# Hat functions of a deformable convolution in PSUM, and one test for far offsets

## The diff under test

Of the four hats of a row, `XP` (relu of dx) and `YM` (relu of -dy) are still written to SBUF; relu(-dx) and relu(dy) are written in place over the offsets in PSUM (`of_x`, `of_y`). VectorE's product `prod_p` and the difference with it are written to PSUM too, over relu(-dx). VectorE's second product, with `XP`, moves ahead of those with relu(-dx), and all of the latter wait for the last hat of the row. GpSimd's operations keep their operands, all in SBUF. The far test no longer reads the hats: three more matmuls give the 288 offsets of all quarters over 96 partitions, ScalarE takes their absolute value and relu(|d| - 1) with a sum, in two pieces, and the reduction to the flag lies within the second and third row of taps. Two more loads bring its weights and biases.

```diff
--- before.py
+++ after.py
...
@@ -35,6 +35,7 @@
 PAD = 2
 ROWS = C // QUADS
 HR, WR = ROWS + 2 * PAD, C + 2 * PAD
+ALL_ROWS, ALL_SETS = 96, QUADS * G * TAPS * 2 // 96
 
 
 NH, HD, WIN = 4, 8, 7
@@ -130,6 +131,8 @@
         nrow = const("nrow")
         mean_of = sb("mean_of", [P, P])
         small = sb("small", [P, 160])
+        w_all = sb("w_all", [P, ALL_SETS, ALL_ROWS])
+        b_all = sb("b_all", [ALL_ROWS, ALL_SETS])
         far = sb("far", [P, 4])
         is_far = sb("is_far", [1, 1], I32)
         xh = sb("xh", [P, HR, C])
@@ -186,8 +189,9 @@
         w_def = cv(TAPS, P)
         img = cv(4, HR, WR)
         stat1 = cv(3, C)
-        hat = cv(2, 4, 3, TQ)
-        over_junk = cv(12 * TQ)
+        hat = cv(2, 2, 3, TQ)
+        over_junk = cv(2 * TQ)
+        cv.at += 22 * TQ
         minus_one = cv(1)
         prod_p, prod_m = cv(3, TQ), cv(3, TQ)
         term = cv(2, 4, 3, TQ)
@@ -207,7 +211,7 @@
         e_inv = cv(NRING)
         ot = cv(NQB // 2, 2, QB)
         IMG_0, IMG_DX, IMG_DY, IMG_DXY = range(4)
-        XP, XM, YP, YM = range(4)
+        XP, YM = range(2)
 
         AT_XP, AT_XM, AT_YP, AT_YM = range(4)
 
@@ -295,6 +299,14 @@
             v = img[:, kind, ky + 1 + y:ky + 1 + y + ROWS, 1 + x:1 + x + C]
             return bass.AP(v.tensor, v.offset, [v.ap[0], [1, 3], v.ap[1], v.ap[2]])
 
+        def of_x(ky):
+
+            return ps[:, 3 * (ky % 2):3 * (ky % 2) + 3, TQ:2 * TQ]
+
+        def of_y(ky):
+
+            return ps[:, 3 * (ky % 2):3 * (ky % 2) + 3, 0:TQ]
+
         def three(a):
             return a.rearrange("p x (h w) -> p x h w", w=C)
 
@@ -344,6 +356,8 @@
             eng.wait_ge(S("w_off_zeroed"), 1)
             for s in range(QUADS):
                 eng.dma_start(w_off[quad(s), :, quad(s)], d["woff"]).then_inc(S("ld_off"), 16)
+            eng.dma_start(w_all[:], d["wall"]).then_inc(S("ld_all"), 16)
+            eng.dma_start(b_all[:], d["ball"]).then_inc(S("ld_all"), 16)
             eng.wait_ge(S("w_def_zeroed"), 1)
             for s in range(QUADS):
                 eng.dma_start(w_def[quad(s), :, quad(s)], d["wdef"]).then_inc(S("ld_def"), 16)
@@ -426,13 +440,19 @@
 
             def offsets(ky):
 
-                past(pe, "hat_y", ky - 1)
+                past(pe, "term_yp", ky - 1)
                 for kx in range(3):
                     for q in (1, 0):
                         at = ps[:, 3 * (ky % 2) + kx, TQ * q:TQ * q + TQ]
                         last = mm(at, w_off[:, 2 * (3 * ky + kx) + q], img[:, IMG_0, PAD:PAD + ROWS, PAD:PAD + C])
                 last.then_inc(S("off"), 1)
 
+            def all_offsets(first, n):
+
+                for j in range(first, first + n):
+                    last = mm(ps[0:ALL_ROWS, 7, TQ * (j - first):TQ * (j - first) + TQ], w_all[:, j], img[:, IMG_0, PAD:PAD + ROWS, PAD:PAD + C])
+                last.then_inc(S("all_off"), 1)
+
             def plain_taps():
 
                 pe.wait_ge(S("ld_def"), LD_DEF)
@@ -457,18 +477,22 @@
             pe.wait_ge(S("img"), 2)
             offsets(0)
             offsets(1)
+            pe.wait_ge(S("ld_all"), 32)
+            all_offsets(0, 2)
             plain_taps()
+            pe.wait_ge(S("all_abs"), 2)
+            all_offsets(2, 1)
             pe.wait_ge(S("w_def_neg"), 1)
+            tap_terms(0, *along_x)
             offsets(2)
-            for ky in range(2):
-                tap_terms(ky, *along_x)
-                tap_terms(ky, *along_y).then_inc(S("tap"), 1)
-            tap_terms(2, *along_x)
-            tap_terms(2, along_y[0])
+            tap_terms(0, *along_y).then_inc(S("tap"), 1)
             pe.wait_ge(S("far_max"), 1)
             pe.wait_ge(S("ld_cst"), 16)
-            pe.transpose(ps[0:1, 7, P:2 * P], far[:, 3:4], ident).then_inc(S("far_turned"), 1)
-            tap_terms(2, along_y[1]).then_inc(S("tap"), 1)
+            pe.transpose(ps[0:1, 7, P:P + ALL_ROWS], far[0:ALL_ROWS, 3:4], ident[0:ALL_ROWS, 0:ALL_ROWS]).then_inc(S("far_turned"), 1)
+            tap_terms(1, *along_x)
+            tap_terms(1, *along_y).then_inc(S("tap"), 1)
+            tap_terms(2, *along_x)
+            tap_terms(2, *along_y).then_inc(S("tap"), 1)
 
 
 
@@ -859,30 +883,31 @@
                 past(ve, "tap", ky - 1)
                 ve.wait_ge(S("hat_xp"), ky + 1)
                 tt(three(t[:, AT_XP]), three(hats[:, XP]), shifted(IMG_DX, ky), ALU.mult).then_inc(S("term_xp"), 1)
-                ve.wait_ge(S("hat_xm"), ky + 1)
-
-                tt(three(t[:, AT_YM]), three(hats[:, XM]), shifted(IMG_DXY, ky, -1, -1), ALU.mult).then_inc(S("ym_begun"), 1)
                 yp = t[:, AT_YP]
                 own(tt(three(yp), three(hats[:, XP]), shifted(IMG_DXY, ky), ALU.mult))
-                both = own(tt(three(prod_p), three(hats[:, XM]), shifted(IMG_DXY, ky, 0, -1), ALU.mult))
-                tt(three(t[:, AT_XM]), three(hats[:, XM]), shifted(IMG_DX, ky, 0, -1), ALU.mult).then_inc(S("term_xm"), 1)
+                ve.wait_ge(S("hat_y"), ky + 1)
+
+                tt(three(t[:, AT_YM]), three(of_x(ky)), shifted(IMG_DXY, ky, -1, -1), ALU.mult).then_inc(S("ym_begun"), 1)
+                tt(three(t[:, AT_XM]), three(of_x(ky)), shifted(IMG_DX, ky, 0, -1), ALU.mult).then_inc(S("term_xm"), 1)
+                if ky == 1:
+                    ve.wait_ge(S("over"), 2)
+                    ve.tensor_reduce(far[0:ALL_ROWS, 3:4], far[0:ALL_ROWS, 0:2], AX.X, ALU.max).then_inc(S("far_max"), 1)
+                both = own(tt(three(of_x(ky)), three(of_x(ky)), shifted(IMG_DXY, ky, 0, -1), ALU.mult))
+                if ky == 2:
+                    ve.wait_ge(S("far_turned"), 1)
+                    own(ve.tensor_reduce(small[0:1, 145:146], ps[0:1, 7, P:P + ALL_ROWS], AX.X, ALU.max))
                 own.sync(both)
-                own(tt(yp, yp, prod_p, ALU.subtract))
+                own(tt(of_x(ky), yp, of_x(ky), ALU.subtract))
                 own.sync()
-                own(tt(three(yp), three(yp), shifted(IMG_DY, ky), ALU.add))
+                if ky == 2:
+                    ve.tensor_scalar(is_far[:], small[0:1, 145:146], 0.0, None, ALU.is_gt).then_inc(S("is_far"), 1)
+                own(tt(three(yp), three(of_x(ky)), shifted(IMG_DY, ky), ALU.add))
                 own.sync()
-                ve.wait_ge(S("hat_y"), ky + 1)
                 if ky < 2:
-                    tt(yp, yp, hats[:, YP], ALU.mult).then_inc(S("term_yp"), 1)
+                    tt(yp, yp, of_y(ky), ALU.mult).then_inc(S("term_yp"), 1)
                 else:
                     for kx in range(3):
-                        tt(yp[:, kx], yp[:, kx], hats[:, YP, kx], ALU.mult).then_inc(S("term_yp"), 1)
-            ve.wait_ge(S("over"), 3)
-            ve.tensor_reduce(far[:, 3:4], far[:, 0:3], AX.X, ALU.max).then_inc(S("far_max"), 1)
-            ve.wait_ge(S("far_turned"), 1)
-            own(ve.tensor_reduce(small[0:1, 145:146], ps[0:1, 7, P:2 * P], AX.X, ALU.max))
-            own.sync()
-            ve.tensor_scalar(is_far[:], small[0:1, 145:146], 0.0, None, ALU.is_gt).then_inc(S("is_far"), 1)
+                        tt(yp[:, kx], yp[:, kx], of_y(ky)[:, kx], ALU.mult).then_inc(S("term_yp"), 1)
 
             ve.wait_ge(S("ld_bias"), 16)
             ve.tensor_scalar(bias_neg, bias_neg, -1.0, None, ALU.mult).then_inc(S("bias_neg"), 1)
@@ -1220,29 +1245,34 @@
                 ac.wait_ge(S("off"), ky + 1)
                 past(ac, "term_yp", ky - 1)
                 past(ac, "term_ym", ky - 1)
-                past(ac, "over", ky - 1)
-                for q, sign, side, done in ((1, 0, XP, "hat_xp"), (1, 1, XM, "hat_xm"), (0, 0, YP, None), (0, 1, YM, "hat_y")):
+                in_x, in_y = of_x(ky), of_y(ky)
+
+                for q, sign, to, of, done in ((1, 0, hat[:, ky % 2, XP], in_x, "hat_xp"), (1, 1, in_x, in_x, None),
+                                              (0, 1, hat[:, ky % 2, YM], in_y, None), (0, 0, in_y, in_y, "hat_y")):
                     for kx in range(3):
                         col = 2 * (3 * ky + kx) + q
-                        last = ac.activation(hat[:, ky % 2, side, kx], ps[:, 3 * (ky % 2) + kx, TQ * q:TQ * q + TQ], ACT.Relu,
-                                             bias=b_off[:, sign, col:col + 1], scale=(1.0, -1.0)[sign])
+                        last = ac.activation(to[:, kx], of[:, kx], ACT.Relu, bias=b_off[:, sign, col:col + 1], scale=(1.0, -1.0)[sign])
                     if done:
                         last.then_inc(S(done), 1)
 
-            def beyond(ky):
-
-                for done in ("hat_xp", "hat_xm", "hat_y"):
-                    ac.wait_ge(S(done), ky + 1)
-                past(ac, "over", ky)
-                ac.activation(over_junk, hat[:, ky % 2].rearrange("p a b n -> p (a b n)"), ACT.Relu, bias=minus_one,
-                              accum_out=far[:, ky:ky + 1]).then_inc(S("over"), 1)
+            def beyond(i, first, n):
+
+                ac.wait_ge(S("all_off"), i + 1)
+                past(ac, "over", i)
```

(18 more changed lines are left out.)

## The program it belongs to

```python
offset = einsum('bchw,oc->bohw', x, w_off) + b_off      # 4 groups x 9 taps x (dy, dx)
py, px = offset's dy, dx + tap's shift + pixel's place
y0, x0 = floor(py), floor(px)
wy1, wx1 = py - y0, px - x0;  wy0, wx0 = 1 - wy1, 1 - wx1
val = x[y0, x0] * wy0*wx0 + x[y0, x0+1] * wy0*wx1 + x[y0+1, x0] * wy1*wx0 + x[y0+1, x0+1] * wy1*wx1
out = relu(einsum('bgckhw,ogck->bohw', val, w_def))      # zero outside the image
```

## Baseline

| | us |
|---|---|
| median of three runs | 273.56 |
| the profiled execution | 274.13 |
| its span (first to last instruction, core 7) | 272.3 |
| spans of the 8 cores | 267.5 to 272.3 |
| VectorE busy, whole span | 217.4 |
| TensorE busy, whole span | 223.1 |
| 15.8 to 55.5 us: VectorE busy | 39.5 |
| 15.8 to 55.5 us: TensorE busy | 25.7 |
| 15.8 to 55.5 us: ScalarE busy | 24.9 |
| 15.8 to 55.5 us: GpSimd busy | 28.2 |

### Profiler output for the unedited kernel

One profiled execution on the slowest core, in us unless ns is written; L12 is line 12 of the kernel. 1 busy time (PEld: TensorE's weight loads), 2 busy tenths in 40 slices (PEclk: granted clock), 3 DMA queues, 4 the chain that ended last, 5 costly groups with the idle time before them and its releaser, 6 DMA issues.

```text
span 272.3 us, 3222 instructions; the slowest of 8 cores (267.5 to 272.3 us)
## 1 busy us (share of the span) xinstructions
PE 223.1 (82%) x1111; PEld 142.2 (52%) x1111; DVE 217.4 (80%) x286; ACT 150.3 (55%) x231; POOL 122.5 (45%) x86
## 2 busy tenths in 40 slices
PE   4998555548789999989486996999758995999993
PEld 4886444338556567429254564566425564664530
DVE  3469999943478736799899999999999999485772
ACT  2288590000868961787786564547867782143750
POOL 5259494732067630017066966666645641202000
PEclk9999797995999999997777577559995579798699
DMA  5792000000000000000351240000000000000000
GB/s 115 148 255 80 0 0 0 0 6 4 1 2 2 1 4 0 0 2 0 77 132 22 57 100 0 0 0 2 1 1 0 0 2 0 0 0 0 0 2 11
DMA packets 7341, 7.00 MB, mean 26 GB/s; under 512 B 4532, under 2 KB 5496, under 8 KB 7192
## 3 DMA queue, kind: packets, MB, share of 16 engines
q1 hardware_dynamic: 7176, 6.73, 10.5%
q10 hardware_dynamic: 144, 0.01, 0.0%
HBM read 4.05 MB, written 0.07 MB: 15 GB/s over the span
## 4 chain that ended last, share of the span: by engine, by line
DVE 38%; PE 37%; issue 16%; ACT 4%; DMA 2%; DVEq 0%; SPq 0%; ACTq 0%
PE ps L408 34%; DVE arena L823 18%; DVE ps L823 9%; DVE arena L1101 3%; PE ps L544 2%; DVE arena L1020 2%; DMA arena<-arena 1%; DVE arena L1040 1%; DMA xh<-in_xh 1%; ACT arena L1287 1%; ACT arena L1264 1%; DVE arena L1038 1%; ACT arena L1227 1%; DVE arena L1032 1%; PE ps L742 1%
## 5 line engine op out<-in xcount | busy, mean ns | idle before, releaser
L1420 POOL TENSOR_TENSOR arena<-arena 128x512 f32<-128x512 f32 (+4 forms) x58 | 110.5, 1908 | 100.5 <-DVE arena L1101 29.9
L408 PE MATMUL ps<-arena 128*32 128x128 f32 (+6 forms) x414 | 82.5, 396 | 16.2 <-DVE arena L823 14.0
L408 PEld LDWEIGHTS ps<-arena 128*128 128x128 f32 (+4 forms) x414 | 50.7, 177 | 49.8 <-issue 23.6
L823 DVE TENSOR_TENSOR arena<-arena 128x768 f32<-128x768 f32 (+8 forms) x43 | 54.3, 1304 | 6.5 <-ACT arena L1227 4.6
L1101 DVE TENSOR_TENSOR_SCAN arena<-arena,ps 128x1024 f32<-128x1024 f32 x24 | 54.9, 2287 | 3.0
L408 PE MATMUL ps<-arena,sel_bc 96*128 96x512 bf16 x96 | 36.3, 516 | 16.4 <-DVE arena L1101 12.7
L1362 ACT ACTIVATE arena<-arena,a_neg 128x1024 f32<-128x1024 f32 x24 | 35.0, 1456 | 19.9 <-DVE arena L1101 18.1
L408 PE MATMUL ps<-cst,arena 128*128 128x128 f32 x192 | 35.9, 344 | 2.9 <-DVE arena L823 2.9
L823 DVE TENSOR_TENSOR ps<-arena,ps 128x1024 f32<-128x1024 f32 x24 | 34.7, 1444 | 0.9 <-DMA arena<-arena 0.9
L408 PE MATMUL ps<-mean_of 128*128 128x128 f32 x174 | 30.1, 338 | 5.2 <-issue 4.2
L408 PEld LDWEIGHTS ps<-mean_of 128*128 128x128 f32 x174 | 28.2, 247 | 8.7 <-issue 7.1
(11 more groups left out here) (153 smaller groups left out, 195.6 us busy)
## 6 DMA issues: line engine op xcount, KB each, us to landing
arena<-arena SPq DMA_DIRECT2D x10, 256.0 KB, 4.0
arena<-in_bias SPq DMA_DIRECT2D x1, 1280.0 KB, 8.5
cst<-in_cst SPq DMA_DIRECT2D x1, 387.5 KB, 5.5
sel_bc<-in_sel_bc SPq DMA_DIRECT2D x1, 384.0 KB
grid<-in_grid SPq DMA_DIRECT2D x1, 384.0 KB, 6.0
arena<-in_woff SPq DMA_DIRECT2D x4, 72.0 KB, 3.5
xh<-in_xh SPq DMA_DIRECT2D x1, 192.0 KB, 3.0
sel_xy<-in_sel_xy SPq DMA_DIRECT2D x1, 192.0 KB, 6.8
```

What stands on the lines that cost most here:

```text
L408: return pe.matmul(o, l, r, start=start, stop=stop, **k)
L823: return ve.tensor_tensor(o, a, b, op)
L1420: return gp.tensor_tensor(o, a, b, op)
```

## Timing with the edit

| | before | after |
|---|---|---|
| median us | 272.71 | 257.38 |
| range us (4 runs each) | 271.71 to 273.59 | 257.27 to 258.37 |
| spans of the 8 cores in the profile | 267.5 to 272.3 | 251.8 to 255.6 |
| last hat product of VectorE ends, slowest core | 55.8 | 43.9 |
| TensorE goes on behind its branch, slowest core | 62.34 | 48.93 |

A forecast was written before the change was run, and what follows sets the result against it. The prediction took VectorE's chain from 15.8 to 55.5 us, held off by GpSimd, as the bound. Blocks 10 us plus far test 1.5 less 0.3, about 11 us net, gave 262.2 us, range 259 to 267.

The forecast's parts named there:

- GpSimd's twelve operations block VectorE for 1.4 us each: Deformable stage: each GpSimd operation beside VectorE's SBUF products holds VectorE off 1.4 us, 16.8 us for twelve.
- The term of the blocks: VectorE's products in the deformable stage: three to six of twelve 1.4 us blocks stay, 8.4 to 12.6 us go, counted 10.
- The branch behind it, 2.6 us before x1, stays: Behind the far test, before x1 at 61.42 us: the branch's 2.6 us was to remain unchanged.
- The 1.2 us for the far test (1.5 less 0.3): Far test moved from behind the last product into the middle saves about 1.5 us; waiting for all four hats costs 0.3.
- the stages behind the copy: Stages after the deformable one: they follow in a chain, so nearly all of the about 11 us should reach the end.
- The strongest way to the other side: Deformable stage: PSUM operands do not spare VectorE, all twelve blocks stay, 1 us a row is added, about 276.5 us.

## Review

### Why the prediction was right in its direction and too small

**The main cause: VectorE is no longer held off by GpSimd.** The prediction said that GpSimd's twelve operations block VectorE for 1.4 us each while both work from SBUF, and that a PSUM operand spares it. This is shown. In the kernel before, a product of 768 elements took 1.74 us on average; with GpSimd's operations cut to 24 elements, and nothing else changed, it took 0.98 us and the kernel 254.7 us instead of 272.1. In the changed kernel the products with a PSUM operand take 0.95 us beside a busy GpSimd. With the hats and products put back into SBUF, and the new far test kept, the average is 1.70 us and the kernel takes 267.2 us. So the PSUM operands are worth 10.4 us of the 14.5 that the ratio gives. With GpSimd cut down in both, the change brings 2.6 us instead of 15: PSUM is not a faster place for an operand, it is one that GpSimd does not contend for.

The Trainium skill says the same on its page "SBUF — State Buffer", section "Who interferes with whom": a VectorE instruction with two SBUF inputs contends with a GpSimd instruction that reads SBUF, one with at most one SBUF input does not, unless it runs in one of VectorE's 2-port modes. These runs agree for the products, with 0.95 against 1.94 us.

**The term of the blocks was mis-sized: 12.0 us went, not 10.** The prediction let three to six of twelve blocks stay and counted 10 us as gone. In the trace the products' time over 0.96 us fell from 17.9 us (23 times 1.738 less 0.96) to 5.9 us (6 times 1.939 less 0.96), so 12.0 us went, within the bounds given, and from the first product to the end of the last there are 11.8 us less. What is left is a good four blocks: one in the first row of taps, and in the second and third a part of one in the first product (1.77 and 1.69 us) and a full one in the second (2.40 us). With only the product and the difference in SBUF again, the difference took 0.96 us and the sum behind it 2.21 us, 260.7 us in all: the order of starting decides, so a count of operations from SBUF alone gives too many blocks.

**"The branch behind it, 2.6 us before x1, stays" failed.** x1 is the first layer's output, made behind the branch. In the kernel before, VectorE idled 2.6 us in front of it; in the changed kernel 0.67 us. I had read the gap as a cost behind the negation of the bias. It is the rest of a delay that begins when VectorE's queue reaches the branch with the flag there, while earlier instructions still run. x1 came 3.1 us behind the branch before, 3.3 us with the flag late again, and 2.8 us in the changed kernel, where the branch is reached right at the end of the last product and the delay runs under the negation. The delay itself hardly shrank: there x1 still began 0.5 us behind the last tap, but only 0.03 us behind it where TensorE's taps ended later.

**The 1.2 us for the far test (1.5 less 0.3) came out about right, but not for the reason given.** The prediction let the shorter path reach the end through x1. x1 moved 2.9 us nearer to the last product, and that is not what counted, as TensorE was later: it has a branch of its own, 3.4 us long (4.1 before). From the end of the last product until TensorE goes on there were 6.4 us before and 5.1 after, mean of the cores: 1.3 us. With the flag made as late as before, and the rest of the change kept, it is 6.4 us again. Without TensorE's branch the kernel took 255.6 us, 1.8 us less (the intervals overlap a little), and the copy of the next layer's statistics came 1.7 us earlier. That 1.3 is so near to 1.2 is luck.

**The term that was left out: TensorE's clock behind the branch.** The twelve matmuls that come next took 2.93 us at a granted clock of 0.50 on seven of the eight cores before, and 1.60 us at 1.00 on four cores of the changed kernel. On average the copy then comes 1.0 us sooner, and 1.3 us on the slowest cores. The idle time of TensorE before these matmuls was 3.8 to 4.2 us on those seven cores before and 2.7 to 3.0 us after; in the kernel without TensorE's branch there was none, and all cores had 1.00. With 2.7 to 3.0 us of idle time the eight cores got anything from 0.50 to 1.00, so the gain is not the same on every core.

**The sum.** The forecast was 262.2 us and the median 257.4, 4.8 us less. Of this 1.8 us are the blocks (11.8 for 10), 0.1 us the way to TensorE, 1.0 us the clock. Another 1.5 us are the stages behind the copy, which take 203.2 us instead of 204.7 on average; the prediction had them unchanged. Their mean granted clock was 0.87 against 0.85, but what raised it was not tested, and that part stays open. About 0.9 us is the starting point: the forecast was counted from 273.56 us, and with the fourth run the median before is 272.71. Against this the first product began 0.3 us later. The parts add up to 5.0 us, near enough to 4.8. So the steps that failed are the size of the blocks and two terms put at nothing, TensorE's clock and a change in the stages behind.

The Trainium skill says on its page "Runtime: NRT & Kernel Launch", section "Instruction fetch mechanics", that a taken branch to a target outside what is already fetched must wait for a fetch. The 3.4 us of TensorE's jump over the general path fit that; no run here varied the length of the jump.

**Small terms.** GpSimd's last operation now overlaps the negation of the bias, which took 2.10 us instead of 1.47, although it has a single tensor input, in SBUF; where GpSimd was done before it began, with the flag late, it took 1.47 us again. This was not in the sum, and was covered by TensorE's branch. No product waited for ScalarE's far test or for the added loads; whether these are behind the 0.3 us by which the first product began later was not tested. The strongest way to the other side, that a PSUM operand does not help while the other is in SBUF, is refuted by the 0.947 us of just such products.

### What to carry to other kernels

Where VectorE runs two-input operations beside GpSimd, compare the mean of a form with its fastest instance in the same trace: the difference times the count is what contention costs, and one operand in PSUM takes it away if banks are free. Only the operations that are in fact held up are worth moving; one that starts just before a GpSimd operation was not. And a flag on which engines branch belongs as early as its data allow: here the delay of a branch ran under work that was already queued, and the engine that the others wait for next was the one whose branch counted. When a stretch behind an idle TensorE gets shorter, look at its granted clock there before giving all of the gain to the wait.

### What was not expected of the hardware

- The same branch on the same flag looks very different in the two queues: the compare-and-branch entry was 0.067 us long in VectorE's and 3.3 to 4.1 us in TensorE's. Yet VectorE, too, came to its next instruction only 3.1 us behind its branch in the kernel before (58.3 to 61.42 us), and never sooner than 2.8 us behind it on any core of the two kernels.
- A GpSimd operation of 24 elements took 0.90 us, one of 768 took 1.81 us where VectorE had a PSUM operand (5.43 us for three) and 2.35 us in turns with VectorE's products. 1.81 and 0.96 make 2.77, so by this estimate the two do overlap by some 0.4 us. The section "Who interferes with whom" of the Trainium skill's page "SBUF — State Buffer" has the loser wait for the whole instruction; as the profile counts instructions, the measured wait is a little shorter, about 1.4 us of 1.81.
- TensorE's last six taps took 5.49 us at a granted clock of 0.50, behind 5.7 us of idle time, in the kernel with its hats and products back in SBUF, and 2.89 us at 1.00, behind 1.8 us, in the changed one. The kernel with the slow ones lost little by it, as a branch ran beneath them.
